# A decoder layer on one core: extra TensorE matmuls of a constant ahead of TensorE's waits in turns 0 to 6

### What is the reference?

```python
s = jnp.mean(jnp.abs(w)) + EPS                       # each attention weight
wq = jnp.clip(jnp.round(w / s), -1.0, 1.0) * s
g = jnp.max(jnp.abs(x), axis=-1, keepdims=True) + EPS
xq = jnp.clip(jnp.round(x * (QB / g)), -QB, QB) * (g / QB)
...
```

### What does the change do?

A helper issues n float32 matmuls of ones (128x128) by ones (128x128) into UP[0], whose result nobody reads. It is called ahead of TensorE's waits in turns 0 and 2 to 6 with the counts below. The memset of ones signals a semaphore of its own, and the other counts of set_up fall by one.

```diff
-            V.memset(ones[:], 1.0).then_inc(set_up, 1)
+            V.memset(ones[:], 1.0).then_inc(ones_ready, 1)
...
-                    act.wait_ge(set_up, 4)
+                    act.wait_ge(set_up, 3)
...
-            pool.wait_ge(set_up, 3)
+            pool.wait_ge(set_up, 2)
...
-            pool.wait_ge(set_up, 4)
+            pool.wait_ge(set_up, 3)
...
                 if pair == 0:
-                    pe.wait_ge(set_up, 1)
+                    pe.wait_ge(ones_ready, 1)
...
+            def keep_busy(n):
+                pe.wait_ge(ones_ready, 1)
+                for _ in range(n):
+                    T.matmul(UP[0][:, 0:P], ones[:], ones[:], start=True, stop=True)
```

More of the change, by code:

```diff
@@ L225, in decoder_layer @@
         gv_ready, ld_sel, ld_ctxt, c_low = sem("gv_ready"), sem("ld_sel"), [sem("ld_ctxt0"), sem("ld_ctxt1")], sem("c_low")
-        set_up, cst16 = sem("set_up"), sem("cst16")
+        set_up, ones_ready, cst16 = sem("set_up"), sem("ones_ready"), sem("cst16")
         wabs_ready, wsum_ps, wscale_ready, winv_ready = sem("wabs_ready"), sem("wsum_ps"), sem("wscale_ready"), sem("winv_ready")
@@ L1498, in turn @@
                 if t1 is not None:
+                    if i == 4:
+                        keep_busy(18)
+                    if i == 5:
+                        keep_busy(5)
                     stack_k(t1)
@@ L1509, in turn @@
                 if t1 is not None:
+                    if i == 4:
+                        keep_busy(3)
+                    if i == 5:
+                        keep_busy(3)
+                    if i == 6:
+                        keep_busy(3)
                     scores_a(t1, 0)
                 if i == 2:
+                    if i == 2:
+                        keep_busy(4)
                     sum_weights(1)
@@ L1522, in turn @@
                 if t1 is not None:
+                    if i == 4:
+                        keep_busy(2)
                     transpose_maxima_a(t1)
                 if t2 is not None:
+                    if i == 5:
+                        keep_busy(2)
+                    if i == 6:
+                        keep_busy(2)
                     scores_b(t2, 0)
@@ L1527, in turn @@
                 if t1 is not None:
+                    if i == 4:
+                        keep_busy(1)
                     exponents_a(t1, 0)
@@ L1535, in turn @@
                 if i == 0:
+                    if i == 0:
+                        keep_busy(9)
                     sum_weights(0)
@@ L1541, in turn @@
                 if i == 0:
+                    if i == 0:
+                        keep_busy(8)
                     gather_peaks(0)
@@ L1553, in turn @@
                 if i == 3:
+                    if i == 3:
+                        keep_busy(2)
                     spread_peaks(0)
                 if t0 is not None:
+                    if i == 3:
+                        keep_busy(3)
+                    if i == 4:
+                        keep_busy(1)
+                    if i == 5:
+                        keep_busy(1)
                     project_v(t0)
@@ L1572, in turn @@
                 if t1 is not None:
+                    if i == 4:
+                        keep_busy(6)
                     transpose_xq2(t1, reader((hTl_ready, t4, 5), (xqT_ready, t0, 1), (xTl_ready, t3, 1), (resA_ready, t2, 1)))
```

### What did one profiled run look like?

The page is one execution under the profiler, slowest core; times in us unless marked ns, Lnnn a source line. Parts: engine busy times, 40 slices in busy tenths (PEclk is TensorE's granted clock), DMA queues, the critical chain, the costliest instruction groups (busy, mean ns, idle before and its releaser), DMA issues.

```text
span 399.0 us, 13745 instructions
## 1 busy us (share of the span) xinstructions
PE 359.2 (90%) x5243; PEld 307.7 (77%) x5258; DVE 338.4 (85%) x1001; ACT 286.1 (72%) x702; POOL 163.7 (41%) x347
## 2 busy tenths in 40 slices
PE   1374768999999999999999999999999999999993
PEld 1163556788888889888888888888889888888782
DVE  7977677898989898989899898989898999876763
ACT  2347686868787878788786969797878788675442
POOL 2415367524445353526363534445453425331212
PEclk9999996999999999999999999999999999999998
DMA  8992000000000000000000000000000000000000
GB/s 299 310 397 98 2 2 2 2 2 4 2 2 15 4 15 2 15 3 17 2 15 2 17 2 15 3 2 16 2 16 2 16 2 16 2 17 1 15 16 26
DMA packets 7297, 13.95 MB, mean 35 GB/s; under 512 B 896, under 2 KB 5760, under 8 KB 6720
## 3 DMA queue, kind: packets, MB, share of 16 engines
q1 hardware_dynamic: 7232, 13.08, 9.5%
HBM read 10.98 MB, written 2.10 MB: 33 GB/s over the span
## 4 chain that ended last, share of the span: by engine, by line
PE 85%; ACT 5%; DVE 4%; POOL 3%; issue 2%; DMA 1%; POOLq 0%; DVEq 0%; ACTq 0%
PE UP L1470 25%; PE ACC L1491 13%; PE PB L1441 7%; PE TR L1478 5%; PE PB L1409 5%; PE PA L1368 4%; PE PB L1428 3%; PE PB L1426 3%; PE PA L1355 3%; PE PA L1357 2%; PE PB L1396 2%; PE PA L1339 2%; PE PA L1320 2%; PE PA L1327 2%; PE PA L1298 1%
## 5 line engine op out<-in xcount | busy, mean ns | idle before, releaser
L1470 PE MATMUL UP<-w13h,xTh 128*128 128x512 f32 (+1 forms) x160 | 53.2, 414 | 0.2 <-DVE xTl L611 0.2
L1026 ACT ACTIVATE th<-UP,gate_s 128x128 f32<-128x128 f32 x128 | 40.3, 372 | 11.8 <-PE UP L1470 11.0
L1491 PE MATMUL ACC<-w2h,hTh 128*128 128x256 f32 x144 | 47.0, 326 | 0.4 <-DVE hTl L674 0.4
L583 DVE TENSOR_REDUCE mB<-PB 128x8 f32<-128x512 f32 x64 | 43.2, 685 | 4.5 <-PE PB L1409 3.7
L1470 PE MATMUL UP<-w13h,xTl 128*128 128x512 f32 (+1 forms) x160 | 46.6, 372 | 0.0
L1470 PE MATMUL UP<-w13l,xTh 128*128 128x512 f32 (+1 forms) x160 | 46.5, 371 | 0.0
L981 ACT ACTIVATE probsB<-PB,b_scale 128x512 f32<-128x512 f32 x64 | 44.0, 689 | 2.5 <-PE PB L1428 1.0
L1491 PE MATMUL ACC<-w2h,hTl 128*128 128x256 f32 x144 | 40.4, 280 | 0.0
L1491 PE MATMUL ACC<-w2l,hTh 128*128 128x256 f32 x144 | 40.2, 279 | 0.0
L666 DVE SCALAR_TENSOR_TENSOR hh<-UP,gate_s,ug 128x128 f32<-128x128 f32 x128 | 38.1, 338 | 0.6
L1441 PEld LDWEIGHTS PB<-vB,probsB 128*64 128x64 f32 x1024 | 32.3, 138 | 6.0 <-issue 5.0
(11 more groups left out here) (164 smaller groups left out, 1046.0 us busy)
## 6 DMA issues: line engine op xcount, KB each, us to landing
w<-w SPq DMA_DIRECT2D x4, 512.0 KB, 10.4
out<-y SPq DMA_DIRECT2D x16, 128.0 KB, 1.7
x_all<-x SPq DMA_DIRECT2D x1, 1792.0 KB, 11.6
cT<-ctx_t SPq DMA_DIRECT2D x1, 1536.0 KB, 9.4
vB<-ctx_v SPq DMA_DIRECT2D x1, 1152.0 KB, 11.7
w2f<-w SPq DMA_DIRECT2D x1, 1024.0 KB, 10.9
c_all<-ctx SPq DMA_DIRECT2D x1, 512.0 KB, 5.8
cT<-ctx_t SPq DMA_DIRECT2D x1, 512.0 KB, 13.2
```

Of the source, the lines that this page charges most:

```text
L583: V.tensor_reduce(mB[:, k * 8:k * 8 + 8], heads(PB[k % 2][:], SEQ), axis=AX.X, op=ALU.max).then_inc(mB_done, 1)
L1026: last = S.activation(th[:, k, e * P:(e + 1) * P], UP[k][:, e * P:(e + 1) * P], ACT.Tanh, scale=gate_s[:, 0, ex:ex + 1] if n else 0.5)
L1470: last = T.matmul(UP[m % 2][:, 0:w_], a[:, t % 2, k], (w13h, w13l)[w][:, k, first:first + w_], start=(n == 0), stop=(n == 5))
L1491: last = T.matmul(ACC[:, 0:HID], a[:, m % 2, e * P:(e + 1) * P], w[:, ex], start=(m == 0 and n == 0), stop=(m == NB - 1 and e == 1 and n = ...
```

### What were the times without the change?

| what | value |
|---|---|
| time, median of 3 | 402.06 us (400.4 to 404.18) |
| the profiled execution: its time, its span | 400.76 us, 399.0 us |
| TensorE matmul busy, share of the span | 359.2 us, 90% |
| VectorE, ScalarE, GpSimd busy | 85%, 72%, 41% |
| chain that ended last, TensorE's share | 85% |
| mean granted TensorE clock | 0.987 |

### What did the forecast say?

Up to about 75 us a chain through the engines was taken to set the end, then TensorE. From 402.1 us, less 5.1 and 2.0, plus 1.5 and 0.5, it forecast 397.0 us, range 393.0 to 401.5.

### What happened to the run time?

Faster: a run takes 1.4% less time than it did.

| | before | after |
|---|---|---|
| time, median (lowest to highest) | 401.44 us (400.40 to 404.18), 4 runs | 395.67 us (395.21 to 397.39), 4 runs |
| the profiled execution: its time, its span | 400.76, 399.0 us | 395.68, 393.9 us |
| TensorE matmul busy | 359.2 us | 372.6 us |
| mean granted TensorE clock | 0.987 | 0.991 |

The ratio is 0.9858, with a 95% interval of 0.9817 to 0.9899. Measured once more beside other kernels (the fifth experiment), the same kernel came to 0.9895 (0.9847 to 0.9943), median 398.99 us. The two medians lie 3.3 us apart, and that distance turned out to be part of the effect: one and the same program has faster and slower executions.

The account below looks back on a forecast made before the run.

Parts of the forecast that it names:

- What bounds the kernel: Before about 75 us, a chain passing between engines sets the end; a microsecond won there moves it by nearly as much.
- The clock as the lever: TensorE runs at its lower level to the middle forties and from 60 to 66 us; constant matmuls filling idle stretches raise it.
- The size of the gain: In the chain up to 85 us: 5.1 us from five source lines, plus 2 us from stacking and projection pieces.
- further stacking and projection: Stacking and projection pieces, near 5 us in all, add 2 us of gain.
- 1.5 that ScalarE and VectorE take back: ScalarE and VectorE, 8.98 and 8.01 of 10 us busy, take back perhaps 1.5 us of the gain.
- 0.5 for an overrun: In the first 10 us, still at the lower level, constant matmuls overrun their gaps by perhaps 0.5 us.
- the 12.8 us at the lower level: Three quarters of the 17 us that five source lines hold in the chain up to 85 us, placed by their starts.
- two fifths of its pieces: The 40% saved when pieces in the chain run at the higher level, from 0.64 over 1.06 us.
- The fit in the gaps: 18 constant matmuls ahead of stack_k take 4.1 us in 4.86, 3 ahead of scores_a 0.7 in 1.10, at the higher level.
- I expect the higher level from about 8 us on: Constant matmuls fill TensorE's idle stretches, so its clock is at the higher level from about 8 us on.
- The forecast of 397.0 us: Time of the whole kernel after the change, with chance 0.62 for faster by over 1%.
- The 408 us case: Clock not up in time: the 18 take 8.1 us in 4.86, losing 3.2 there, about 3 elsewhere; chance of slower 0.09.

Follow-up runs that it names:

- the fifth experiment: The whole change with all 87 constant matmuls, unaltered, measured again against the kernel before: median 398.99 us, ratio 0.9895.

### Why was the prediction right, and where it was not?

The main cause of the measured outcome is TensorE's clock. In the kernel before, TensorE worked at the lower of its two levels (1.2 GHz) up to about 47 us and again from 61 to near 68 us, in stretches in which it stood idle at many waits; the constant matmuls bring it to the higher one (2.4 GHz) near 5 us. With the same 87 matmuls made tiny the kernel took 401.98 us against 402.05 before; at full size it took 395.67 us in one series and 398.99 in another.

- **What bounds the kernel.** The prediction said that up to 75 us a chain through all engines sets the end and that a gain there carries through. It does. The changed kernel was profiled twice, at 395.68 and at 399.54 us. In the first, the better execution, the first transpose_h (the transpose of the experts' hidden values that stood at 74.5 us) started 5.1 us earlier and the span was 5.1 us shorter; in the second it was 1.2 and 1.3 us; with only the matmuls of turns 0 to 4, or only those of turns 5 and 6, both were shorter by 2.4 to 2.5 us.
- **The clock as the lever.** It read the two levels from one piece, the 16 score matmuls, at two places, 1.06 us at 39 us and 0.64 us at 59, and from the granted clock of 0.60 behind a thin stretch. After the change that piece took 0.64 us at both. The Trainium skill, "TensorE: Matmul & The Clock Gate", Part 1, says that "the default state is throttled, and activity releases the throttle"; the run with tiny matmuls, whose instructions were all there and whose score matmuls still took 1.06 us, agrees.
- **The size of the gain.** It put 5.1 us on the score, exponent, attend and stacking matmuls that lie on the chain and 2.0 on further stacking and projection, less 1.5 that ScalarE and VectorE take back and 0.5 for an overrun: 5.1 us net. Measured at the first transpose_h: 5.1 us in the better execution, 1.2 in the other; turns 0 to 4 alone and turns 5 and 6 alone gave 2.4 each. That the better execution meets the sum to a tenth is luck, as its terms do not: the second low stretch, part of the 12.8 us at the lower level, gave 0.8 us instead of two fifths of its pieces, since nothing was gained from attend_b at 54.8 us to transpose_x2 (of the residual x) at 65.4, and the overrun did not come. The other engines take back where they set the chain after the change: from 14.0 to 21.4 us and from 51.9 to 57.7 us it runs nearly without a break over VectorE's own pieces, and ahead of transpose_x2 TensorE waits 1.26 us for ScalarE. What they take back in all was not measured by itself.
- **The fit in the gaps.** It priced a constant matmul at 0.45 us at the lower level and 0.23 at the higher; measured were 0.43 (9 in 3.88 us) and 0.23 to 0.25 (18 in 4.18 us, 8 in 2.03). It put the 18 ahead of the first tile's stack_k, the piece behind the longest gap (4.86 us), at 4.1 us; they took 4.62 in the first trace, in which they began at the lower level, and 4.18 in the second, in which they did not, and stack_k started earlier in both than before. The 0.5 us for an overrun in the first 10 us has no counterpart: the kernel's own pieces there started no later than before (at 4.84, 7.52 and 9.11 us instead of 4.98, 7.86 and 9.44).
- **The step that failed: "I expect the higher level from about 8 us on".** The clock rose even earlier, near 5 us, but it did not stay. In the execution of 395.68 us it fell once, from 11 to 15 us, where the first tile's projections still ended 0.3 us earlier than before. In one of 399.54 us, the same program, it fell near 25, 42 and 65 us, each time behind gaps of 0.6 to 1.6 us that the change had left open, and each fall cost 1.0 to 1.4 us, 3.6 in all. Over nine executions of this program the time goes with the mean granted clock: 399.0 to 399.5 us at 0.986, 397.4 and 398.0 at 0.990, 395.2 to 395.7 at 0.991 to 0.995. The forecast of 397.0 us lies in the middle of the nine times, 395.2 to 399.5, but falls had no term in its sum, so that it fits both series is in part luck. With 21 more constant matmuls in the gaps, the profiled execution showed none of the three falls, and four times lay between 395.3 and 396.4 us.
- **The other side.** The 408 us case needed the clock not to rise ahead of the first stack_k. Even with all 26 matmuls of turns 0 to 3 taken out it rose within the 18, which took 5.65 us instead of the 8.1 of that case, and stack_k was 0.5 us late, not 3.2.

What decides, in one execution, whether the clock falls behind such a gap stays open: in the 395.68 us execution of the whole change TensorE was busy 3.15 us of the 5 from 35 to 40 us, and with the matmuls of turns 4 to 6 alone, which are the same there, 3.15 us too, yet it fell at 41 us only in the second. In the 399.54 us execution of the whole change it was busy 3.45 us there, and the clock fell as well. The Trainium skill, "TensorE: Matmul & The Clock Gate", Part 1, says that the number of slow matmuls at a start differs from run to run of one kernel. In the two traces of this program the starts hardly differ (the first nine constant matmuls took 3.88 and 3.79 us); what differs is the falls behind them, one against three.

### What carries over to other kernels?

Where TensorE waits in a chain that other engines share, look at the duration of one repeated piece early and late in the trace: 1.06 against 0.64 us says that idling has a price beyond the wait itself. Work without a use, sized by its measured price (here 0.23 to 0.25 us at the higher level) to end just before the wait does, buys it back, and an overrun of some tenths of a microsecond is forgiven where the pieces behind it get shorter. Where gaps are left, expect the gain to scatter: with gaps of 0.6 to 1.6 us left, nine executions ran from 395.2 to 399.5 us, and one series of them alone would have told half of it. More matmuls are not better by themselves: the 29 of turns 5 and 6 alone gave 398.10 us, no worse than the 398.99 of all 87 in their second series.

### What did the runs show of the hardware?

- The granted clock is shown as 1.00 up to its first fall even where the engine works at the lower level: before the change every stretch up to 60 us has 1.00, and the same 16 score matmuls take 1.06 us at 39 us and 0.64 at 59. Durations of a repeated piece are the safer reading, and the mean of 0.987 hides the first 47 us. With the matmuls of turns 0 to 4 alone the mean is 0.969 and the profiled execution is faster than that of before (398.35 against 400.76 us). With those of turns 5 and 6 alone it is 0.999, though up to 33 us that kernel runs like the one before.
- A fall of the clock in a chain of waits costs less than its length: in the execution of 399.54 us the stretch from 40 to 45 us has a granted clock of 0.68, so about 3.2 us of it are at half speed (0.32 x 5 us x 2), and this fall cost 1.2 us.
- The kernel before scatters too (400.3 to 405.1 us in 19 runs), and what does it stays open. Its mean clocks differ from run to run (0.956 to 0.987) but do not order the times: the three slowest, 404.1 to 405.1 us, have 0.986, and those of 400.3 to 401.0 us have 0.987. With the matmuls of turns 5 and 6 alone four runs lay within 0.4 us.
